# Graph attention kernel: logits transposed three units into the next chunk instead of one, weights at unit 8, with two halves of logits

## The edit

The transpose of a chunk's logits moves from unit 1 of the next chunk to unit 3, the transpose of its weights from unit 6 to unit 8, softmax parts 0 to 2 from units 1 to 3 to units 2 to 4, the messages from 22 to 24 units behind, and the sums from 25 to 27 units behind. The logits get two halves, so that the first logits of a chunk wait for the transpose of two chunks ago and not of the last one.

```diff
--- before.py
+++ after.py
@@ -46,7 +46,7 @@
 EDGES_LAST = EDGES - FULLQ * P * P - ROWS_LAST * P
 
 
-SUM = 25
+SUM = 27
 WORD_BASE = 64
 WORD_HALF = WORD_BASE * 2 ** (NU - 1)
 LN_HALF = NTP // 2
@@ -692,7 +692,7 @@
     QUADS = T // QT
     RING = 2 * NU
     LEAD = 5
-    MSG = 22
+    MSG = 24
     XR = 8
 
     AHEAD = 6
@@ -717,7 +717,7 @@
         hot_n = sb("a_hot_n", [P, 2, QT, P], F32R)
         hot_e = sb("a_hot_e", [P, 2, QT, P])
         pos = sb("a_pos", [P, 2, 2, D])
-        lg = sb("a_lg", [P, H, T])
+        lg = sb("a_lg", [P, 2, H, T])
         linear = sb("a_linear", [P, H, T])
         near_rel = sb("a_near_rel", [P, T])
 
@@ -1004,14 +1004,14 @@
                     nc.vector.scalar_tensor_tensor(pos[:, h % 2], f_ps[:, h % FS], 0.0, att, ALU.max,
                                                    ALU.mult).then_inc(settled, 1)
 
-                def logits_of(c, h, sums):
+                def logits_of(c, h, into_lg, sums):
                     if sums:
                         dve.wait_ge(added, sums[0] * NU + (sums[2] + 1))
                     else:
                         dve.wait_ge(settled, c * NU + (h + 1))
                     if h == 0:
-                        wait_past(dve, rows_done, c)
-                    nc.vector.tensor_reduce(lg[:, :, 2 * h:2 * h + 2].rearrange("p h t -> p t h"),
+                        wait_past(dve, rows_done, c - 1)
+                    nc.vector.tensor_reduce(into_lg[:, :, 2 * h:2 * h + 2].rearrange("p h t -> p t h"),
                                             pos[:, h % 2].rearrange("p t (h c) -> p t h c", c=C), AX.X,
                                             ALU.add).then_inc(lg_ready, 1)
 
@@ -1096,8 +1096,10 @@
                         blocks = blocks_of(word)
                     if isinstance(c, int):
                         halves = [xl_e[:, (c + b) % 2 * T:(c + b) % 2 * T + T, :] for b in range(2)]
+                        into_lg = lg[:, c % 2]
                     else:
                         odd = word // WORD_HALF
+                        into_lg = lg[:, bass.ds(odd, 1)].rearrange("p o h t -> p (o h) t")
                         halves = [xl_e.rearrange("p (s t) w -> p s t w", s=2)[:, bass.ds(s, 1)].rearrange("p o t w -> p (o t) w")
                                   for s in (odd, (odd + 1) & 1)]
                     for h in range(NU):
@@ -1110,9 +1112,9 @@
                         if msgs:
                             messages(msgs[0], halves[msgs[1] % 2], msgs[2])
                         if has_logits(c):
-                            logits_of(c, h, sums)
-                        if softmax_in(c) and 1 <= h <= 3:
-                            softmax(c - 1, h - 1)
+                            logits_of(c, h, into_lg, sums)
+                        if softmax_in(c) and 2 <= h <= 4:
+                            softmax(c - 1, h - 2)
 
                         if first and h == 2:
                             make_masks()
@@ -1151,12 +1153,12 @@
                                                 xl_e[:, pp * T + 2 * hh + u, :], start=(u == 0), stop=(u == 1))
                     last.then_inc(sum_done, 1)
 
-                def turn_logits(cc):
+                def turn_logits(cc, pp):
                     pe.wait_ge(lg_ready, (cc + 1) * NU)
                     wait_past(pe, exs_ready, cc)
                     wait_past(pe, soft, cc * SOFT)
                     pe.wait_ge(linear_ready, cc + 1)
-                    nc.tensor.matmul(lgr_ps, lg[:, :, :].rearrange("p h t -> p (h t)"), k.ident[:, :], start=True, stop=False)
+                    nc.tensor.matmul(lgr_ps, lg[:, pp].rearrange("p h t -> p (h t)"), k.ident[:, :], start=True, stop=False)
                     nc.tensor.matmul(lgr_ps, linear[:, :, :].rearrange("p h t -> p (h t)"), k.ident[:, :], start=False, stop=True).then_inc(rows_done, 1)
 
                 def turn_weights(cc):
@@ -1175,9 +1177,9 @@
                     for h in range(NU):
                         if has_logits(c):
                             logits_of(c, p, h)
-                        if softmax_in(c) and h == 1:
-                            turn_logits(c - 1)
-                        if softmax_in(c) and h == 6:
+                        if softmax_in(c) and h == 3:
+                            turn_logits(c - 1, (p + 1) % 2)
+                        if softmax_in(c) and h == 8:
                             turn_weights(c - 1)
                         sums = behind(c, h, SUM)
                         if sums:
```

## What the kernel has to compute

```python
xl = (x @ W_l).reshape(n, H, C)          # H = 4 heads, C = 64
xr = (x @ W_r).reshape(n, H, C)
feat = xl[src] + xr[dst]
feat = jnp.where(feat >= 0, feat, NEG_SLOPE * feat)
logits = jnp.einsum('ehc,hc->eh', feat, att)
seg_max = jax.ops.segment_max(logits, dst, num_segments=n)
ex = jnp.exp(logits - seg_max[dst])
seg_sum = jax.ops.segment_sum(ex, dst, num_segments=n)
alpha = ex / (seg_sum[dst] + 1e-16)
msg = alpha[:, :, None] * xl[src]
out = jax.ops.segment_sum(msg, dst, num_segments=n)
```

## Where the time went without the edit

| what | value |
|---|---|
| device time, median of 3 runs | 2513.68 us (2512.08 to 2522.16) |
| the profiled execution, its own time and span | 2514.08 us, span 2512.2 us |
| busy: TensorE, VectorE, ScalarE, GpSimd | 1987.6, 1502.3, 1209.8, 1295.6 us |
| first and last transpose of logits in the trace | 232.9 and 1643.6 us |
| one gather on GpSimd, 928 of them | 1037 ns |
| mean granted TensorE clock | 0.889 |

### Its profile

How to read it: one execution, slowest core, us unless ns; L and a number is a source line. 1 busy time by engine, 2 the same in 40 slices (tenths; PEclk the granted TensorE clock), 3 DMA queues, 4 the chain that set the end, 5 groups by cost and what they waited for, 6 DMA issues and landing times. The chain is left out here.

```text
span 2512.2 us, 43586 instructions
## 1 busy us (share of the span) xinstructions
PE 1987.6 (79%) x9736; PEld 1692.1 (67%) x9737; DVE 1502.3 (60%) x3587; ACT 1209.8 (48%) x2833; POOL 1295.6 (52%) x1213
## 2 busy tenths in 40 slices
PE   3975787888787888888878878868967519999994
PEld 2754676776676767666767667758856418888884
DVE  5964777787787777777777777778455311111110
ACT  2542555565565556555655565557545302322221
POOL 3346666666666666666666666600004543444442
PEclk9987999899998998899989989989965559999997
DMA  7676666666666666666666666616412355666665
GB/s 215 230 247 184 198 191 188 183 197 191 185 203 175 193 189 195 183 192 195 198 184 187 195 188 190 183 48 201 143 42 99 126 151 131 146 139 145 143 142 143
DMA packets 259365, 430.81 MB, mean 171 GB/s; under 512 B 46025, under 2 KB 130872, under 8 KB 259180
## 3 DMA queue, kind: packets, MB, share of 16 engines
q1 hardware_dynamic: 156320, 227.87, 29.1%
q0 software_dynamic: 66272, 154.09, 24.6%
q10 hardware_dynamic: 36716, 48.20, 6.3%
HBM read 365.32 MB, written 71.10 MB: 174 GB/s over the span
## 5 line engine op out<-in xcount | busy, mean ns | idle before, releaser
L820 POOL DMA_INDIRECT ring<-xl_rows,a_idx x928 | 962.2, 1037 | 501.4 <-issue 244.4
L1137 PE MATMUL a_f_ps<-a_xr_w,a_hot_n 128*128 128x256 f32 x1856 | 576.1, 392 | 66.5 <-ACT a_hot_n L884 34.9
L1139 PE MATMUL a_f_ps<-ring,ident 128*128 128x256 f32 x1856 | 584.5, 396 | 14.7 <-issue 14.3
L1150 PE MATMUL a_o_ps<-ring,a_hot_e 128*128 128x264 f32 x1856 | 534.5, 412 | 47.8 <-issue 24.7
L1137 PEld LDWEIGHTS a_f_ps<-a_xr_w,a_hot_n 128*128 128x128 f32 x1856 | 371.6, 202 | 146.4 <-issue 45.6
L1150 PEld LDWEIGHTS a_o_ps<-ring,a_hot_e 128*128 128x128 f32 x1856 | 365.5, 203 | 133.0 <-issue 49.2
L1004 DVE SCALAR_TENSOR_TENSOR a_pos<-a_f_ps,att_cols 128x512 f32<-128x512 f32 x464 | 316.6, 682 | 212.1 <-remote 141.5
L901 ACT ACTIVATE a_hot_e<-a_far_e,one 128x512 f32<-128x512 f32 x232 | 167.6, 722 | 357.6 <-remote 193.7
L1014 DVE TENSOR_REDUCE a_lg<-a_pos 128x8 f32<-128x512 f32 x464 | 316.4, 682 | 24.1 <-remote 23.4
L1022 DVE TENSOR_TENSOR ring<-ring (+1 forms) x464 | 317.1, 683 | 7.1 <-ACT ring L929 5.3
L1139 PEld LDWEIGHTS a_f_ps<-ring,ident 128*128 128x128 f32 x1856 | 302.9, 200 | 20.8 <-issue 20.4
(11 more groups left out here) (324 smaller groups left out, 2169.0 us busy)
## 6 DMA issues: line engine op xcount, KB each, us to landing
a_xr_w<-xr_rows SPq DMA_DIRECT2D x464, 256.0 KB
a_rel_bc<-rel_rows ACTq DMA_DIRECT2D x116, 256.0 KB
x_w<-in_L_ffn_W_dram SPq DMA_DIRECT2D x56, 512.0 KB
ring<-xl_rows,a_idx POOLq DMA_INDIRECT x928
ring<-disp_rows SPq DMA_DIRECT2D x56, 257.0 KB
xr_rows<-xr_parts SPq DMA_DIRECT2D x50, 256.0 KB, 2.1
xl_rows<-xl_sb SPq DMA_DIRECT2D x50, 132.0 KB, 1.8
j_xl<-xl_rows SPq DMA_DIRECT2D x25, 264.0 KB, 2.9
```

Source lines behind the costliest of these rows:

```text
L820: nc.gpsimd.indirect_dma_start(xl_e[:, p * T + 2 * h + u, :], None, k.xl_rows, bass.IndirectOffsetOnAxis(ap=idx[:, p, 2 * h + u:2 * h + u ...
L1137: nc.tensor.matmul(f_ps[:, h % FS, u, :], hot_n[:, j % 2, 2 * g + u, :], xr_w[:, h % XR, a, :].bitcast(F32R), start=(a == 0), stop=False)
L1139: last = nc.tensor.matmul(in_heads(f_ps[:, h % FS, u, :]), k.ident[:, :], heads_of(xl_e[:, p * T + 2 * h + u, :])[:, :, 0:C], start=False, ...
L1150: last = nc.tensor.matmul(o_ps[:, o_slot(hh), 0:XW], hot_e[:, j % 2, 2 * g + u, :], xl_e[:, pp * T + 2 * hh + u, :], start=(u == 0), stop= ...
```

## Forecast, written ahead of the run

The prediction took the once-a-chunk meeting of TensorE and VectorE at the transposes, not one full engine, to set the pace: 2513.7 - 125 (waits gone) + 6 (two more units at the end) = 2395 us, range 2325 to 2460 us.

## On the chip

Run time stayed within half a per cent, down by 0.27%.

| | median | range |
|---|---|---|
| before, 20 runs | 2517.86 us | 2512.08 to 2525.17 |
| changed, 20 runs | 2510.86 us | 2501.14 to 2516.64 |

The ratio is 0.9973, with a 95% interval of 0.9965 to 0.9981: 7 us faster, where 2395 us was predicted. The profiled execution took 2509.8 us, its span was 2507.9 us.

What follows compares the result with a forecast made beforehand.

Steps and rivals of the forecast that it cites:

- The waits at the transposes: TensorE's waits before the transposes of logits and weights, 97.0 and 59.8 us; four fifths of 156.8 us, 125 us, should go.
- The additional distance: Messages and sums two units further behind: no added work, but two more units at the end, about 6 us.
- the strongest way to the other side: Gathers wait for sums two units later, run five units ahead, land late: about 2540 us; slower by over 0.5%, chance 0.06.
- the meeting of TensorE and VectorE at the transposes once in a chunk: TensorE waits for VectorE's last reduction, VectorE for the logits' transpose before its next first logits; claimed to set the pace.
- The floor of the prediction: GpSimd's gathers, 942.24 us, plus 238.6 us between them, 1181 us; no more than 269 us of 1450 could be gained.

## Afterwards

### Why the prediction was wrong

**What was predicted.** In the profile before, TensorE stood 157 us in all before the two transposes that each chunk has, and I took four fifths of it as gain: 2395 us. Measured were 2510.86 us, 7 us less than before, ratio 0.9973.

**What held.** The waits at the transposes did go, from 156.8 us to 2.4 us in the rows counted. The additional distance cost nothing: with only the messages and the sums of the kernel before moved two units back the ratio was 0.9997 (0.9977 to 1.0017). So the strongest way to the other side, gathers that start too late since the ring has less slack, was not real either, although 43.4 us of TensorE's waits for landings appeared. The 2540 us that the prediction gave for it was not added up from any rows.

**The step that failed.** It was to take the meeting of TensorE and VectorE at the transposes once in a chunk for what sets the pace, and so to count TensorE's waits there as time that their place in the loop cost. They were not its price. Three measurements show it. The waits went, and TensorE's idle time stayed: 275 us and then 285 us of 1450, now before the matmuls of logits and sums. With only the messages and sums moved, and the transposes in their old place, 53 of the 173 us of waits at them went too, and the time did not change. And in the kernel before with half of its gathers left out, the transposes again in their old place, no wait at them from 200 to 1300 us was longer than 1.9 us; it took 2187 us, and the changed kernel with the same half left out 2185 us (in both VectorE is full, so the equal times alone would prove little). In the full kernel the engines are held up anyway, and the profile books the idle time at whatever line stands there.

The floor of the prediction had the same fault. It counted GpSimd's gathers and the time between them, 1181 us, and took the 248.2 us of its waits for sums as time that a change could win. They were still 243.9 us after the change.

**The main cause.** The gathers on GpSimd set the pace, and the change does not touch them. Leaving out every second gather took 300 us off the changed kernel (2185 us against 2486 on the same chip), until VectorE was full (494.6 of 500 us). Halving the bytes of each gather took 7 us off, and leaving out a third of TensorE's matmuls for the logits 8 us, each in one run and neither clear of the spread. In 1450 us of the attention GpSimd spent 941 us in gathers, 248 us between them and 244 us waiting for sums; before the change it was 942, 239 and 248 us. For a unit of two gathers that is 2.6 us of gathers with the time between them, and 0.5 us of waits. The waits come in pauses of about 2 us, most often after 6 to 10 gathers: 103 pauses of over 1 us in 400 units before, 105 after. A unit took 3.15 us, before and after alike.

**Why GpSimd pauses.** While it gathers without a break, the others see TensorE's progress late and in bunches. VectorE's waits of over 0.5 us for a matmul ended a median of 6.2 us after the end that the trace shows for it. VectorE, ScalarE and GpSimd are then often let go together: in 106 of the 114 pauses of over 1 us from 200 to 1600 us in the kernel before an increment of TensorE's semaphore for the logits is recorded, the first a median of 1.4 us after GpSimd has stopped. But 23 of VectorE's 67 long waits ended while GpSimd was gathering, so a pause is not the only way out of them. The run that shows which way this works: with half rows gathered into a buffer of their own, so that GpSimd waited for no sum, the kernel took 3089 us, where half rows in the ring had taken 2480; in it VectorE was busy 26.7 of 30 us while GpSimd stood and 13.7 of 38 us while GpSimd gathered, and over the whole run about 100% and 35% of the time. So GpSimd's wait for sums is, by these runs, no loss that a longer lead would win back. It is the gap in which the rest moves on. With every second gather left out most were followed by a gap of over 1 us (320 of 400), no two recorded increments of TensorE from 500 to 1000 us came within 0.2 us, and VectorE was busy 494.6 of 500 us.

**The ports.** A slowdown of the engines at the memory itself is the obvious other reading. The Trainium skill, "SBUF — State Buffer", section "SBUF: two separate sides", says that a transfer and a computing engine do not slow each other at the memory, and that TensorE's and ScalarE's ports wait for nobody. The runs show no port waiting: VectorE's instruction that makes the messages took a median of 0.68 us in the changed kernel and in the one whose gathers waited for no sum. But ScalarE was busy 8.7 of 38 us while GpSimd gathered and 19.7 of 30 us while it stood, idle at waits for semaphores, so ports that do not meet are no promise that the engines run free of each other.

**What stays open.** Which part of a gather holds the increments back, GpSimd's own work or what it sends to the DMA queues, was not separated; halving the bytes alone did not matter. Nor is it shown whether the increments are late or the matmuls themselves, as the ends of matmuls in the trace are estimates; around the pause that was looked at closely, the next units' matmuls are recorded as starting without a long gap. The delay has no fixed size: with only the messages and sums moved its median was 4.0 us (65 waits). What ends a burst at 6 to 10 gathers is open too: with two PSUM slots for the logits instead of four, TensorE waited 214.6 us for VectorE, the kernel became only 20 us longer (one run), and the bursts were mostly 6 or 8 gathers long. I had forecast 200 us and bursts of 4. The 7 us that the change did bring were not traced to one of its parts.

### What to carry to other kernels

An engine's idle time is no price tag for the line at which it stands. Adding up an engine's busy time, issue gaps and waits does not name the one that sets the pace either, since with its waits counted every engine's time comes to the whole stretch. When no engine of a loop is full and waits move about freely, leave out half of one engine's work at a time, and see whether the change touches the engine whose work counts: here such runs (300 us for every second gather, 8 us for a third of TensorE's matmuls for the logits) told more than all rows of waits.

### What the runs showed of the hardware

- Indirect gathers issued from GpSimd back to back (one each 1.26 us) hold up how TensorE's progress reaches VectorE, ScalarE and GpSimd: VectorE's waits of over 0.5 us ended a median of 6.2 us after the matmul's shown end, and up to 18.4 us of idle time stood before one instruction of VectorE in the run in which some 30 gathers came in a row. Where a gap of over 1 us followed most gathers, there was no bunching.
- GpSimd's time for a gather did not depend on its bytes: a median of 0.96 us for rows of 1056 bytes and of 528 bytes.
- The granted clock rose from 0.91 to 0.95 from 200 to 1650 us with the change, and this brought no time. It was 1.00 from 500 to 1000 us with half of the gathers, where TensorE was busy 483 of 500 us.
